# Batch 0 of a pre-norm attention and expert kernel: weights of the projections in two transfers, late weights split on GpSimd, rotation on VectorE, first pass over three banks

### What does this kernel compute?

```python
q = (x @ W_Q.T).reshape(Bsz, Sl, HEAD_DIM, HEADS)      # x: layer-normed, 8 x 256 x 256
k = (x @ W_K.T).reshape(Bsz, Sl, HEAD_DIM, KV)         # 16 heads, 8 key heads of 16
v = (x @ W_V.T).reshape(Bsz, Sl, HEAD_DIM, KV)
q = compute_rope(q); k = compute_rope(k)
scores = jnp.einsum('bsdkg,btdk->bkgst', q, k) / jnp.sqrt(E)
w = jax.nn.softmax(scores, axis=-1)
ctx = jnp.einsum('bkgst,btdk->bkgsd', w, v)
x = x + ctx @ W_O.T
```

### Which lines change?

`wa_raw[:, 0:1024]` is loaded in two transfers of 512 columns, each copied on ACT and split on DVE by itself (the second split stands behind the normalisation). `W_O` goes with the last transfer. The split of the other 2704 columns moves on ACT behind batch 0's last stack copy, and its subtraction from DVE to POOL, behind `we_lo` of batch 0. Batch 0's rotation is done on DVE (`rope_0`). The memsets of the stacks move behind `attn_rs` of batch 0. Step 0 has a pattern of its own, `STEP_0`, in which all but the last two turns of `Q` come first and the three turns of `L` (front of batch 1) stand among the last turns of `F`. Batch 0's first pass takes the three banks in turn.

```diff
+FREE_BANKS = (0, 1, 2, 0, 1, 2, 0, 1, 2, 0, 1, 2, 0, 1, 2, 0)
+STEP_0 = "QQQQQQQFFFFQFQLFLFLF"
...
-                for c in PATTERN_A:
+                for c in STEP_0 if step == 0 else PATTERN_A:
...
-            sp.dma_start(wa_raw[:, 0:O_UP], w_a[:, 0:O_UP]).then_inc(c_in["qkvo"], 16)
+            for k in range(KD):
+                c = slice(k * 512, (k + 1) * 512)
+                sp.dma_start(wa_raw[:, c], w_a[:, c]).then_inc(qkv_in[k], 16)
...
-            sp.dma_start(wa_raw[:, O_UP:W_A], w_a[:, O_UP:W_A]).then_inc(c_in["shared"], 16)
+            sp.dma_start(wa_raw[:, O_WO:W_A], w_a[:, O_WO:W_A]).then_inc(c_in["shared"], 16)
...
             def front(b):                    # GpSimd
                 rstd("attn", b)
+                if b == 0:
+                    stacks_ready()           # the memsets of qs and ks
...
                 for t in range(NT):
-                    rope_a(b, t)
+                    if b >= 1:
+                        rope_a(b, t)
...
                 ops.tensor_tensor(we_lo[:, c], we_raw[:, c], we_hi[:, c].bitcast(F32), ALU.subtract).then_inc(we_lo_r, 1)
                 yield
+                if b == 0:
+                    for i, c in enumerate((slice(O_WO, O_UP), slice(O_UP, W_A))):
+                        pool.wait_ge(wa_rest_hi, i + 1)
+                        ops.tensor_tensor(wa_lo[:, c], wa_raw[:, c], wa_hi[:, c].bitcast(F32), ALU.subtract).then_inc(wa_rest_lo, 1)
...
-            act.wait_ge(c_in["qkvo"], 16)
-            ops.activation(wa_hi[:, 0:O_WO], wa_raw[:, 0:O_WO], ACT.Copy).then_inc(wa_hi_r, 1)
+            for k in range(KD):
+                c = slice(k * 512, (k + 1) * 512)
+                act.wait_ge(qkv_in[k], 16)
+                ops.activation(wa_hi[:, c], wa_raw[:, c], ACT.Copy).then_inc(wa_hi_r, 1)
...
             def stack_hi(b, t):
                 act.wait_ge(a_rope, at(b, NT, t + 1))
+                if b == 0:
+                    act.wait_ge(setup, 13)
...
             def front(b):                    # ScalarE
                 if b == 1:
-                    ops.activation(wa_hi[:, O_WO:O_UP], wa_raw[:, O_WO:O_UP], ACT.Copy).then_inc(wa_hi_r, 1)
                     act.wait_ge(c_in["shared"], 16)
-                    ops.activation(wa_hi[:, O_UP:W_A], wa_raw[:, O_UP:W_A], ACT.Copy).then_inc(wa_hi_r, 1)
+                    for c in (slice(O_WO, O_UP), slice(O_UP, W_A)):
+                        ops.activation(wa_hi[:, c], wa_raw[:, c], ACT.Copy).then_inc(wa_rest_hi, 1)
...
+            def rope_0(t):                   # VectorE
+                dve.wait_ge(a_raw, t + 1)
...
+                ops.tensor_tensor(t1, src, cos, ALU.mult)
+                ops.tensor_tensor(t2[..., 0, :], src[..., 1, :], sin, ALU.mult)
+                link(ops.tensor_tensor(t2[..., 1, :], src[..., 0, :], sin, ALU.mult))
+                ops.tensor_tensor(src[..., 0, :], t1[..., 0, :], t2[..., 0, :], ALU.subtract)
+                ops.tensor_tensor(src[..., 1, :], t1[..., 1, :], t2[..., 1, :], ALU.add).then_inc(a_rope, 1)
...
             def front(b):                    # VectorE
                 stats("attn", x)
                 if b == 0:
-                    weights(1, 0, O_WO)
+                    weights(0)
                 yield
                 normalise("attn", b, x, hA, a_h)
+                if b == 0:
+                    weights(1)
                 yield
                 split(bP[0], aT_hi[:, :], aT_lo[:, :], a_hi, b + 1, a_lo)
-                if b == 1:
-                    weights(2, O_WO, O_UP)
-                    weights(3, O_UP, W_A)
...
+                if b == 1:                   # TensorE, transposes of hA
+                    pe.wait_ge(a_ev_dve, 3)
                 four(bP[0], hA).then_inc(a_ps, 1)
...
-                if b + 1 < BATCHES:          # TensorE, stack transposes
+                if 1 <= b < BATCHES - 1:
                     pe.wait_ge(a_lo, b + 2)
```

More of the change, by code:

```diff
@@ L235, in build @@
         xl_in, xw_in, xs_out = (ring(n, 2) for n in ("xl_in", "xw_in", "xs_out"))
-        c_in = {n: sem(f"{n}_in") for n in ("ident", "rope", "tab", "qkvo", "shared", "b1", "b2", "b3", "b4")}
-        e_in = ring("e_in", E_LOADS)
+        c_in = {n: sem(f"{n}_in") for n in ("ident", "rope", "tab", "shared", "b1", "b2", "b3", "b4")}
+        e_in, qkv_in = ring("e_in", E_LOADS), ring("qkv_in", KD)
         setup, setup_r, bias_r, nm_in = sem("setup"), sem("setup_r"), sem("bias_r"), sem("nm_in")
+        wa_rest_hi, wa_rest_lo = sem("wa_rest_hi"), sem("wa_rest_lo")
         wa_hi_r, wa_lo_r, we_hi_r, we_lo_r = sem("wa_hi_r"), sem("wa_lo_r"), sem("we_hi_r"), sem("we_lo_r")
@@ L339, in stack_bank, with first_banks, first_bank @@
             return bP[(n + 1) % 2]
-        def first_bank(u):
-            return (bS[0], bS[1], bC[1])[FIRST_BANKS[u]]
+        def first_banks(b):
+            return FREE_BANKS if b == 0 else FIRST_BANKS
+        def first_bank(b, u):
+            return (bS[0], bS[1], bC[1])[first_banks(b)[u]]
         def probs(a, h, tc):
@@ L454, in _, with stacks_ready @@
                 ops.memset(vv[i][:, :], 1.0).then_inc(setup, 1)
[L455 to L461, removed]
+            pool.wait_ge(setup, 7)
+            def stacks_ready():
+                for t in range(NT):
+                    ops.memset(qs[t][:, :].bitcast(F32), 0.0).then_inc(setup, 1)
+                    ops.memset(ks[t][:, :].bitcast(F32), 0.0).then_inc(setup, 1)
+                pool.wait_ge(setup, 11)
+                for t in range(NT):
+                    ops.memset(k_stack(t)[:, :, 2, 0:1].bitcast(F32), 1.0).then_inc(setup, 1)
+                pool.wait_ge(setup, 13)
             def rstd(n, b):
@@ L869, in stack_copy, with weights @@
                 ops.tensor_copy(stack_dst(n), stack_bank(n).rearrange("p (a n) -> p a n", a=4)).then_inc(a_ev_dve, 1)
-            def weights(i, a, z):
-                split(wa_raw[:, a:z], wa_hi[:, a:z], wa_lo[:, a:z], wa_hi_r, i, wa_lo_r)
+            def weights(k):
+                c = slice(k * 512, (k + 1) * 512)
+                split(wa_raw[:, c], wa_hi[:, c], wa_lo[:, c], wa_hi_r, k + 1, wa_lo_r)
+            def rope_0(t):
+                dve.wait_ge(a_raw, t + 1)
+                t1, t2 = (u[:, :].rearrange("p (h e j) -> p h e j", e=2, j=8) for u in (rt1, rt2))
+                cos = cosr[:, 0, t].rearrange("p h (o j) -> p h o j", o=1).broadcast_to([P, 24, 2, 8])
+                sin = cosr[:, 1, t]
+                src = raw[t][:, :].rearrange("p (h e j) -> p h e j", e=2, j=8)
+                ops.tensor_tensor(t1, src, cos, ALU.mult)
[3 more added lines that the diff above has]
+                ops.tensor_tensor(src[..., 1, :], t1[..., 1, :], t2[..., 1, :], ALU.add).then_inc(a_rope, 1)
+                dve.wait_ge(a_rope, t + 1)
             def front(b):
@@ L878, in front @@
                 if b == 0:
-                    weights(1, 0, O_WO)
+                    weights(0)
                 yield
                 normalise("attn", b, x, hA, a_h)
+                if b == 0:
+                    weights(1)
                 yield
                 split(bP[0], aT_hi[:, :], aT_lo[:, :], a_hi, b + 1, a_lo)
-                if b == 1:
-                    weights(2, O_WO, O_UP)
-                    weights(3, O_UP, W_A)
                 yield
             def project(b):
-                for _ in range(5):
+                if b == 0:
+                    dve.wait_ge(c_in["rope"], 16)
+                    rope_0(0)
+                yield
+                if b == 0:
+                    rope_0(1)
+                for _ in range(4):
                     yield
@@ L1235, in front @@
                     pe.wait_ge(a_raw, at(b, NT, 0))
+                if b == 1:
+                    pe.wait_ge(a_ev_dve, 3)
                 four(bP[0], hA).then_inc(a_ps, 1)
@@ L1241, in project @@
                 if b == 0:
-                    pe.wait_ge(wa_lo_r, 1)
+                    pe.wait_ge(wa_lo_r, KD)
                 else:
@@ L1290, in scores @@
                 a, g, h = u // 4, u // 2 % 2, u % 2
-                before = [i for i in range(u) if FIRST_BANKS[i] == FIRST_BANKS[u]]
+                banks = first_banks(b)
+                before = [i for i in range(u) if banks[i] == banks[u]]
                 if before:
                     pe.wait_ge(a_max, at(b, 16, before[-1] + 1))
-                elif FIRST_BANKS[u] < 2 and b >= 1:
+                elif banks[u] < 2 and b >= 1:
                     pe.wait_ge(a_exp, at(b, 16, 0))
@@ L1358, in output @@
                 if b == 0:
-                    pe.wait_ge(wa_lo_r, 3)
+                    pe.wait_ge(wa_rest_lo, 2)
                 else:
```

10 lines of the change are left out of this document (4 added, 6 removed).

### Where does the old version spend its time?

The page is one execution under the profiler, slowest core; times in us unless marked ns, Lnnn a source line. Parts: engine busy times, 40 slices in busy tenths (PEclk is TensorE's granted clock), DMA queues, the critical chain, the costliest instruction groups (busy, mean ns, idle before and its releaser), DMA issues.

```text
span 697.6 us, 10415 instructions
## 1 busy us (share of the span) xinstructions
PE 524.6 (75%) x3562; PEld 423.7 (61%) x3562; DVE 414.6 (59%) x1005; ACT 278.3 (40%) x586; POOL 272.7 (39%) x384
## 2 busy tenths in 40 slices
PE   3276878888888988887652579999067898988866
PEld 2153545656565756564542479899056787877766
DVE  2443556757675766564424367976156787876642
ACT  2404454555546463615200247555022334333322
POOL 3606160736364545403022433432477544533200
PEclk9656989999999999989976699999679999999998
DMA  7500000010101010101000374444611011100000
GB/s 293 232 0 17 2 16 16 27 37 17 47 1 48 1 47 2 46 1 47 15 16 16 119 262 106 107 111 104 205 38 54 9 38 46 47 15 16 1 16 30
DMA packets 31347, 39.56 MB, mean 57 GB/s; under 512 B 9632, under 2 KB 27552, under 8 KB 30400
## 3 DMA queue, kind: packets, MB, share of 16 engines
q1 hardware_dynamic: 26016, 25.31, 10.9%
q0 software_dynamic: 4432, 9.33, 5.3%
q10 hardware_dynamic: 848, 4.26, 1.6%
HBM read 27.25 MB, written 11.51 MB: 56 GB/s over the span
## 4 chain that ended last, share of the span: by engine, by line
PE 54%; DVE 20%; ACT 11%; DMA 6%; issue 4%; POOL 3%; ACTq 2%; SPq 0%; DVEq 0%; POOLq 0%
PE bank_c L1301 5%; PE bank_s L1201 4%; ACT pT L705 3%; DVE nmx L909 3%; PE bank_p L1201 3%; PE bank_s L1332 3%; PE bank_g L1205 3%; PE bank_c L1205 3%; PE bank_c L1283 3%; PE bank_g L1207 2%; PE bank_c L1206 2%; PE bank_g L1206 2%; PE bank_c L1207 2%; DMA tb_x<-row_ids 2%; PE bank_p L1569 2%
## 5 line engine op out<-in xcount | busy, mean ns | idle before, releaser
L705 ACT ACTIVATE pT<-bank_s 128x512 f32<-128x512 f32 x128 | 69.5, 595 | 39.7 <-PE bank_s L1332 39.3
L909 DVE TENSOR_REDUCE nmx<-bank_c 128x2 f32<-128x512 f32 x80 | 55.1, 689 | 40.6 <-PE bank_c L1301 36.3
L568 POOL DMA_INDIRECT xt<-h_rows,tb_x x39 | 38.0, 975 | 64.1 <-DMA tb_x<-row_ids 56.2
L1301 PE MATMUL bank_c<-kT,qT 64*128 64x256 f32 x160 | 42.6, 348 | 25.0 <-DVE nmx L909 20.2
L472 POOL TENSOR_TENSOR rt<-raw,rope_sb 128x384 f32<-128x384 f32 x16 | 16.1, 1004 | 115.0 <-ACT raw L644 101.9
L1301 PEld LDWEIGHTS bank_c<-kT,qT 64*128 64x128 f32 x160 | 25.4, 198 | 49.2 <-DVE nmx L909 37.9
L850 DVE TENSOR_TENSOR mh_lo<-bank_s,mh_hi 128x512 fp32r<-128x512 f32 (+1 forms) x42 | 27.3, 651 | 37.0 <-ACT mh_hi L634 36.8
L1332 PE MATMUL bank_s<-qT,kT 64*128 64x512 f32 x128 | 36.9, 514 | 10.1 <-ACT pT L705 6.0
L577 POOL DMA_INDIRECT yg<-y_rows,row x32 | 31.5, 983 | 22.0 <-DMA y_rows<-yt 13.4
L1580 PE MATMUL bank_c<-w3q,fT_hi 128*128 128x256 f32 x96 | 27.3, 316 | 13.2 <-DVE fT_lo L850 13.2
L1283 PE MATMUL bank_c<-pT,vv 128*32 128x256 f32 x512 | 35.1, 393 | 1.3 <-ACT pT L705 1.2
(11 more groups left out here) (278 smaller groups left out, 1763.7 us busy)
## 6 DMA issues: line engine op xcount, KB each, us to landing
y_rows<-yt SPq DMA_DIRECT2D x39, 128.0 KB, 2.3
we_raw<-in_w_e SPq DMA_DIRECT2D x4, 1216.0 KB, 13.8
xL<-in_x SPq DMA_DIRECT2D x8, 256.0 KB, 3.0
xW<-in_x SPq DMA_DIRECT2D x8, 256.0 KB, 2.8
h_rows<-hB SPq DMA_DIRECT2D x8, 256.0 KB
x_mid<-xW SPq DMA_DIRECT2D x8, 256.0 KB, 2.2
xB<-x_mid SPq DMA_DIRECT2D x8, 256.0 KB, 4.2
out_y<-xB SPq DMA_DIRECT2D x8, 256.0 KB, 2.1
```

The source lines that it names most:

```text
L568: ops.indirect_dma_start(xt[i % 4][:, :], None, h_d[:, :], bass.IndirectOffsetOnAxis(ap=tb_x[:, i:i + 1], axis=0)).then_inc(m_in[i % 4], 16)
L705: ops.activation(probs(a, h, tc), bS[h], ACT.Exp).then_inc(a_exp, 1)
L909: ops.tensor_reduce(dst, first_bank(u).rearrange("p (st n) -> p st n", st=NT), AX.X, ALU.max, negate=True).then_inc(a_max, 1)
L1301: ins = nc.tensor.matmul(first_bank(u)[:, st * S:(st + 1) * S], qT[r, q0:q0 + P], kT[r, a * S:(a + 1) * S], start=True, stop=True)
```

### What were the times without the change?

| | us |
|---|---|
| median of three runs | 705.36 (703.39 to 705.97) |
| span of the profiled execution, first to last instruction | 697.6 |
| busy PE / DVE / ACT / POOL | 524.6 / 414.6 / 278.3 / 272.7 |

### What did the forecast say?

The chain of waits through the first 35 us, with PE doing little, was taken as the bound. Gains of 2.8 at the first product and 11.7 at first scores fall to 8.0 at batch 1's product: 705.36 - 8.0 = 697.4, range 694 to 701.5.

### What happened to the run time?

The kernel now needs 1.0% less time.

The changed kernel took 699.31 us (median of 7 runs, 694.79 to 706.69), the kernel before 704.28 beside it (7 runs, 703.02 to 705.97). The ratio, 0.9898 with an interval of 0.9869 to 0.9928, leaves out one disturbed run of the change (706.69) and makes it about 7.2 us faster, between 5.1 and 9.2, where the medians of all runs lie 5.0 apart. The forecast was 697.4, range 694 to 701.5.

A forecast was written before the change was run, and what follows sets the result against it.

The forecast's parts named there:

- POOL's wall: Before batch 1's `hA`: POOL's late split of 2192 columns, 4.95 us, ends last at 36.6; gain falls from 11.7 to 8.0.
- rival 2: Start: both weight halves land at 7.22, first product at 11.85; with worse collisions gain 5 to 6, 700 us; chance 0.13.
- Transfer: Start: the two halves of the weights land at 4.8 and 6.0 us instead of together at 7.22.
- `hA` beside the memsets: Batch 0's normalisation on DVE beside POOL's memsets: 0.66 alone plus 0.60, bounds 0 and 1.9; ends at 7.4.
- the first mark: Start of the first product on PE: forecast at 10.05 against 12.85, a gain of 2.8 us.
- Rotation: Batch 0, on DVE: 1.95 us where POOL took 3.3; collision with POOL's `stack_lo` 0.6, bounds 0 and 1.1.
- rival 3: ACT before `we_hi`: `we_raw` lands late, at 23.5 or later gain under 4, 702 to 706 us; chance 0.08.
- Three banks: Batch 0's first pass: DVE's 0.70 per unit is the pace instead of 1.58, yet no gain of their own.
- The sum: Whole run: span 697.6 less 8.0 is 689.6; median 7.8 above the span, so 705.36 - 8.0 = 697.4 us.
- the equal distance to the end: Sign of being right: from batch 1's product near 41 on, the distance to the end equals the earlier kernel's.
- Rival 4: Batch 0's second pass: PE idle from 31 to 38 keeps the clock at 0.50, some 9 us, 707 us; chance 0.05.
- Rival 1: Between 20.8 and 28.5: denser start lifts the clock, late copies up to 2.4 us sooner, 695 us; chance 0.13.

### Why was the prediction right, and where its steps were off?

The path was right: the start shortened as forecast, and POOL's wall behind it set batch 1's product. Each mark was 1.2 to 1.5 late, because the first was. The time does not tell the forecast from rival 2: 699.3 lies between 697.4 and that rival's 700, and the first product, 11.43, nearer to its 11.85 than to 10.05, though for another reason than its landing.

**Transfer.** The landings were mis-sized: 6.13 and at the latest 6.77 (when ACT took the second half), where 4.8 and 6.0 were forecast. The estimate shared time out in proportion to bytes behind x, 1.2 us for a half; in nine profiles the first half took 1.9 to 2.7 and the second 0.6 to 1.1 more. Rival 2's landing of both at 7.22 did not come.

**`hA` beside the memsets.** 1.26 was forecast, 1.39 measured, but the form was wrong: not a surcharge but a wait for POOL's large memsets. So an earlier landing would have given nothing either: with weights at 5.74 the first product still came at 11.43. Of the 1.4 us that the first mark missed, 1.26 went when the memsets moved and the weights landed at 5.52. The 1.26 us beside POOL's `qs` in the earlier trace rows, from which the 0.60 was taken, may be such a wait too: `hA` ended there at 26.71, 0.15 after POOL's `ks`, which followed `qs` directly (26.06, 0.50 long). The rule of the Trainium skill ("SBUF — State Buffer", "Who interferes with whom") that a two-port operation of DVE and a POOL operation block each other agrees, if `hA` runs as a two-port operation, which no row says: `hA` waits, while the split of two SBUF inputs beside a memset took 0.68.

**Rotation.** 1.95 us forecast, 1.76 from 15.16 to 16.92 measured alone; the collision 0.6 forecast, 0.66 measured. The first scores were 1.2 later than forecast, 25.04 against 23.8: the first mark's shortfall, handed on. ACT didn't wait for `we_raw`: its copy of `we_hi` started at 21.01, directly behind its last stack part; rival 3 is out. That the rotation's move is worth anything at the product or in time is not shown: with it undone the product came 0.4 later, under another clock, and the times overlap.

**Wall.** Right, and shown by taking it away: 5.2 us at the product. The 2192 columns took 4.80 (4.95 forecast), DVE waited 5.81 ("some 6"). From the first scores to the product the forecast has 17.15 and the run 17.41. The forecast of 40.95 was missed by 1.5, the shortfall of the first mark again. With the memsets moved the three marks were 10.17, 23.30 and 40.71, for 10.05, 23.8 and 40.95, but that is in part luck: there the landing was 0.7 later than forecast, and the 0.60 of collision was gone.

**Three banks.** The sentence that "three banks give nothing of their own, because POOL ends last" is wrong. They bring 2.6 us at the product, 3.2 counted from the first scores, since the copy that starts the wall stands behind the pairs. My own working had the pairs at their faster pace in it; only the conclusion drawn from it was false.

**The sum.** I took the difference between the runs' median and the span, 7.8, as time outside the span. It is 1.9: the profiled execution of the change took 696.01 with a span of 694.1. The one of before, span 697.6, was thus an execution of about 699.5, at the low end of the 699.0 to 712.5 that this kernel showed. The pair of profiles therefore shows 3.5 us and the runs about 7; subtracting the gain from the median was right for another reason than the one I gave: time outside the span drops out of a difference.

**After the mark.** Of 7.0 us at batch 0's `nmx` transposes 5.0 are left at batch 3's, 5.2 at batch 7's, and 3.5 at the end of the span, so the equal distance to the end that was to show the forecast right is not in this pair of profiles; from 5.2 to 3.5 the cause stays open. In phase A the clock has a share: between 51 and 101 the changed kernel had it low for two stretches of some 13 and 9 us, the kernel before for 10 and 7. The first two of these rows of the change answer to the earlier trace rows; columns as there, with the share of the DMA engines and GB/s at the end. The second fence has the low stretches of the kernel before.

```profile
23.00:53.00 30.00, 16.22 (x71) 11.50 (x69) 15.23 (x32) 7.08 (x12) 15.75 (x16) 0.67 0.15 53
71.00:94.00 23.00, 18.01 (x104) 12.35 (x102) 14.34 (x28) 10.51 (x20) 10.17 (x17) 0.82 0.04 14
52.00:65.00 13.00, 9.02 (x42) 4.91 (x42) 2.65 (x4) 7.39 (x14) 6.56 (x9) 0.50 0.07 21
86.00:95.00 9.00, 7.08 (x30) 5.14 (x34) 3.92 (x8) 5.46 (x10) 4.76 (x8) 0.50 0.10 31
```

```profile
60.00:70.00 10.00, 6.96 (x33) 3.42 (x34) 1.96 (x3) 6.55 (x12) 5.21 (x7) 0.50 0.11 28
94.00:101.00 7.00, 5.83 (x26) 4.25 (x30) 3.25 (x5) 4.29 (x8) 3.26 (x4) 0.51 0.14 37
```

That need not be so in each execution: the kernel without the wall and with later memsets had 10 and 7 there. Rival 4 took the clock to be low until 53 and then high, and missed the stretch from 60 to 70 that the kernel before has too; a low clock after 50 was therefore no sign against the forecast. The stretch from 71 to 94 reads 0.82 and not 1.00 because the second low stretch, from 86 to 95 with a high clock before it, now reaches into it. The stretch from 23 to 53 reads 0.67 and not 0.50, and the time was not slower. Rival 1's high clock before 28.5 did not come in the change; it came with the rotation on POOL, from about 26.

### What carries over to other kernels?

When work leaves a busy engine, look at what is queued behind it on the engine that takes it, and put it behind the next batch's short urgent instructions: here 6 us of splits in front of 1 us of `attn_rs` cost 5.2 us at that batch's product. An engine that ends last does not make the steps before it free; ask what starts it. Compare a forecast with a median, but never with one profile whose own time you haven't placed among the runs.

### What did the runs show of the hardware?

- A VectorE instruction with one SBUF tensor as input (256 columns) ended 0.14 to 0.15 us after the last of four large GpSimd memsets in seven kernels, wherever among them it began; it took 1.07 to 1.68 there and 0.41 in their absence.
- Of two 256 KB transfers of one queue the first was there 1.9 to 2.7 us behind x in nine profiles, the second 0.6 to 1.1 later; one of 512 KB was there 2.7 us behind x in its only profile.
- In the changed kernel's first product the 128x512 matmuls stood 0.43 us apart at a granted clock of 1.00, and 0.23 at the same figure later. In the run with the memsets later the spacing changed at 14.2, in mid product. Such a change brought the first scores of the two kernels with one bank 0.5 to 0.7 forward.
- The kernel before took 699.0 us in a run with a mean granted clock of 0.914, and 709.2 in one with 0.891: over its 45 runs beside the experiments time and clock go together (correlation -0.89), which is why marks of one profile are read for order, and a time from several runs.
